# First four tiles normed on VectorE, first queries and scores in halves, shifts ahead of maxima, last routing inside the FFN

**Profiler page.** The page is one execution under the profiler, slowest core; times in us unless marked ns, Lnnn a source line. Parts: engine busy times, 40 slices in busy tenths (PEclk is TensorE's granted clock), DMA queues, the critical chain, the costliest instruction groups (busy, mean ns, idle before and its releaser), DMA issues.

```text
span 722.8 us, 11443 instructions
## 1 busy us (share of the span) xinstructions
PE 697.6 (97%) x4056; PEld 603.8 (84%) x4056; DVE 510.5 (71%) x951; ACT 343.4 (48%) x638; POOL 350.3 (48%) x354
## 2 busy tenths in 40 slices
PE   4899999999999999999999999999998999999998
PEld 4678778887888878887888878888888999999998
DVE  4996676767676688778778688787889455563645
ACT  3655344434534444443443444343547836474653
POOL 5869384754847365762838456573776400000000
PEclk9999999999999999999999999999999999999999
DMA  8001101120012102111111201012032723222111
GB/s 276 20 29 34 52 19 44 34 83 25 30 44 70 51 19 73 34 47 41 49 45 50 71 19 61 31 60 73 17 128 80 258 62 101 88 75 88 44 60 44
DMA packets 32056, 45.69 MB, mean 63 GB/s; under 512 B 3968, under 2 KB 17024, under 8 KB 32000
## 3 DMA queue, kind: packets, MB, share of 16 engines
q1 hardware_dynamic: 31184, 44.38, 19.2%
q10 hardware_dynamic: 816, 0.59, 0.3%
HBM read 31.33 MB, written 13.63 MB: 62 GB/s over the span
## 4 chain that ended last, share of the span: by engine, by line
PE 74%; issue 10%; DVE 7%; POOL 6%; ACT 1%; DMA 1%; POOLq 0%; DVEq 0%; ACTq 0%
PE attn_ps L611 12%; PE attn_ps L613 12%; PE attn_ps L612 11%; PE score_ps L611 10%; PE score_ps L613 10%; PE score_ps L612 9%; POOL pT_lo L551 4%; DVE ring L1142 1%; PE qr_ps L737 1%; PE qr_ps L735 1%; PE qr_ps L736 1%; PE shift_ps L611 1%; PE max_ps L611 1%; PE shift_ps L613 1%; PE max_ps L613 1%
## 5 line engine op out<-in xcount | busy, mean ns | idle before, releaser
L551 POOL TENSOR_TENSOR pT_lo<-ring,pT_hi 128x512 fp32r<-128x512 f32 x163 | 212.9, 1311 | 202.6 <-ACT ring L967 202.0
L966 ACT ACTIVATE pT_hi<-ring 128x512 fp32r<-128x512 f32 x169 | 106.3, 629 | 243.6 <-DVE ring L1244 222.5
L1142 DVE SCALAR_TENSOR_TENSOR ring<-edges_sb,score_ps 128x512 f32<-128x512 uint8 x169 | 115.7, 684 | 105.2 <-PE score_ps L613 96.6
L611 PE MATMUL score_ps<-qT_hi,xnT_hi 128*128 128x512 f32 (+1 forms) x468 | 167.5, 358 | 4.2 <-DVE ring L1142 3.1
L613 PE MATMUL score_ps<-qT_hi,xnT_lo 128*128 128x512 f32 (+1 forms) x468 | 165.8, 354 | 0.0
L612 PE MATMUL score_ps<-qT_lo,xnT_hi 128*128 128x512 f32 (+1 forms) x468 | 165.1, 353 | 0.0
L611 PE MATMUL attn_ps<-pT_hi,xn_hi 128*128 128x512 f32 (+1 forms) x364 | 142.3, 391 | 5.0 <-POOL pT_lo L551 2.4
L613 PE MATMUL attn_ps<-pT_hi,xn_lo 128*128 128x512 f32 (+1 forms) x364 | 137.0, 376 | 0.0
L612 PE MATMUL attn_ps<-pT_lo,xn_hi 128*128 128x512 f32 (+1 forms) x364 | 136.7, 376 | 0.0
L967 ACT ACTIVATE ring<-ring 128x512 f32<-128x512 f32 x169 | 104.1, 616 | 0.0
L611 PEld LDWEIGHTS score_ps<-qT_hi,xnT_hi 128*128 128x128 f32 x468 | 87.9, 188 | 18.4 <-issue 3.0
(11 more groups left out here) (186 smaller groups left out, 1047.1 us busy)
## 6 DMA issues: line engine op xcount, KB each, us to landing
edges_sb<-in_edges SPq DMA_DIRECT2D x26, 256.0 KB, 2.7
xhatT_out<-r_sb SPq DMA_DIRECT2D x26, 256.0 KB, 2.3
edges_sb<-in_edges SPq DMA_DIRECT2D x13, 320.0 KB, 2.9
x<-in_x SPq DMA_DIRECT2D x13, 256.0 KB, 2.7
x_out<-x SPq DMA_DIRECT2D x13, 256.0 KB, 2.0
qT_hi<-xhatT_out SPq DMA_DIRECT2D x13, 256.0 KB, 2.8
qT_lo<-xhatT_out SPq DMA_DIRECT2D x13, 256.0 KB, 3.0
ring<-x_out SPq DMA_DIRECT2D x13, 256.0 KB, 6.2
```

Source lines behind the costliest of these rows:

```text
L551: g.tensor_tensor(pT_lo[:, h % 3], slot(h), pT_hi[:, h % 3], ALU.subtract).then_inc(probs_split, 1)
L611: pe.matmul(out_ps, lhs[0], rhs[0], start=start, stop=False)
L966: a.activation(pT_hi[:, h % 3], slot(h), ACT.Exp, scale=1 / TINY).then_inc(exp_hi_out, 1)
L1142: v.scalar_tensor_tensor(out=slot(s), in0=edges_here, scalar=1.0, in1=score_ps[s % 2][:], op0=ALU.subtract, op1=ALU.add).then_inc(masked, 1)
```

**Starting point.**

- median of 3: 724.74 us (724.55 to 724.88)
- profiled execution: 724.59 us, span 722.8 us
- PE busy: 697.6 us (97%)
- DVE (VectorE) busy: 510.5 us (71%)
- ACT (ScalarE) busy: 343.4 us (48%)
- POOL (GpSimd) busy: 350.3 us (48%)
- chain that ended last: PE 74%, issue 10%, DVE 7%, POOL 6%
- granted TensorE clock: 1.0 throughout

**Reference program.**

```python
def _layernorm(x, eps=1e-05): return (x - mean(x)) / sqrt(var(x) + eps)

# x (3327, 256) fp32, adj (3327, 3327) bool, Wq, Wk, Wv (256, 256)
n = _layernorm(x)
q, k, v = n @ Wq.T, n @ Wk.T, n @ Wv.T
mask = adj.T
attn = where(mask, softmax(where(mask, q @ k.T, -1e30), axis=1), 0)
x = x + attn @ v

# top-2 mixture of 64 experts with one shared FFN of width 1024, capacity 256
n = _layernorm(x)
probs, idx = top_k(softmax(n @ router_w.T), 2)
# an assignment is kept if its rank within its expert is below 256
y = gelu(n @ w1.T + b1) @ w2.T + b2
x = x + sum over the kept assignments of prob * y
```

**Change tried.** The first loads carry two tiles each instead of four, and the loads of Wq and Wk go onto the same queue right behind the first of them. The first four tiles take their mean and variance from an aggregate on VectorE, GpSimd makes the inverse root for two tiles at a time, and VectorE norms all four; the other tiles keep the old way, in groups (4, 8), (8, 12), (12, 18), (18, 22), (22, 26). The second half of the first queries gets its own PSUM tile, and the first score step is done in two halves of the queries, each behind its own split. At some steps (the first of each even half, and two of the last half) VectorE's shift goes ahead of the maximum and the mask. In the last half, the transpose of a normed group is two steps later, its logits come behind a hidden product of the FFN, and the routing of the third batch is done inside the FFN, with results taken ahead of routing.

```diff
-        LOADS = [(m, m + 4) for m in range(0, 16, 4)] + [(m, m + 2) for m in range(16, TILES, 2)]
-        NORMS = [(m, min(m + 4, TILES)) for m in range(0, TILES, 4)]
+
+        LOADS = [(0, 2), (2, 4), (4, 8), (8, 12)] + [(m, m + 2) for m in range(12, 22, 2)] + [(22, TILES)]
+        NORMS = [(4, 8), (8, 12), (12, 18), (18, 22), (22, TILES)]
...
-        X_SLOT = (0, 1, 2, 3, 4, 5, 6, 7, 10, 12, 14, 15)
+        X_SLOT = (0, 1, 2, 3, 4, 5, 7, 9, 11, 13, 15)
...
-        wqk = [slot(i).rearrange("p (k d) -> p k d", k=KC) for i in (11, 13)]
+        wqk = [slot(i).rearrange("p (k d) -> p k d", k=KC) for i in (12, 14)]
...
+        def query_out(blk, part):
+            return q_ps if part == 0 else max_ps[:] if blk == 0 else score_ps[0][:]
...
             load_x(0)
+            sp.dma_start(wqk[0], Wq.rearrange("(k p) d -> p k d", p=P)).then_inc(wqk_in, 16)
+            sp.dma_start(wqk[1], Wk.rearrange("(k p) d -> p k d", p=P)).then_inc(wqk_in, 16)
             load_x(1)
+            load_x(2)
             load_edges(0, 0)
-            load_x(2)
-            load_x(3)
+            for i in range(3, 6):
+                load_x(i)
             load_edges(0, 1)
-            load_x(4)
-            load_x(5)
+            for i in range(6, 8):
+                load_x(i)
             load_edges(0, 2)
-            for i in range(6, len(LOADS)):
+            for i in range(8, len(LOADS)):
                 load_x(i)
+            sp.dma_start(rw_nat, router_wT.rearrange("(k p) e -> p k e", p=P)).then_inc(rw_in, 16)
...
+            for p in range(2):
+                pool.wait_ge(first_var_made, p + 1)
+                pair = slice(2 * p, 2 * p + 2)
+                g.tensor_tensor(rstd1[:, pair], first_var[:, pair], minus_half[:, pair], ALU.pow).then_inc(first_rstd_made, 1)
+            xn_rest(0)
             group_norm(0)
             group_norm(1)
-            xn_rest(0)
-            group_norm(2)
             xn_rest(1)
-            xn_rest(2)
...
-                if s % 4 == 0 and 3 + s // 4 < len(NORMS):
-                    group_norm(3 + s // 4)
-                if u == 3 and b % 2 == 1 and b >= 3:
+                if s in (3, 7, 11):
+                    group_norm(2 + s // 4)
+                if u == 3 and b % 2 == 1 and 3 <= b < HALVES:
...
+                if u == 3 and b == HALVES:
+                    sums_lo((b - 3) // 2)
+                if s % 2 == 1 and 2 + s // 2 < UNITS:
+                    xn_rest(2 + s // 2)
...
             def prep_turn(u):
                 if u < 2:
-                    pe.wait_ge(xn_by_act, u + 1)
-                    pe.wait_ge(xn_by_dve, u + 1)
+                    pe.wait_ge(xn_by_dve, 2 * u + 2)
                 else:
-                    pe.wait_ge(xn_by_act, 2 * u)
+                    pe.wait_ge(xn_by_act, 2 * u - 2)
...
+                if s == 0:
+
+                    for i in range(2):
+                        pe.wait_ge(q_split, i + 1)
+                        cols = slice(i * B, (i + 1) * B)
+                        for k in range(KC):
+                            mm = split_product(score_ps[0][:, cols], (xnT_hi[:, k, 0:P], xnT_lo[:, k, 0:P]),
+                                               (q_wide[0][:, k, cols], q_wide[1][:, k, cols]), k == 0, k == KC - 1)
+                    mm.then_inc(scores_ready, 1)
+                    return
...
             product_a(0)
+            prep_turn(0)
             product_a(1)
-            prep_turn(0)
             prep_turn(1)
             first_queries(0)
             first_queries(1)
-            prep_turn(2)
...
+                if u == 10 and g is not None and b < HALVES:
                     turn_xhat(g)
-                if u == 12 and g is not None:
+                if u == 12 and g is not None and b < HALVES:
                     logits(g)
+                if u == 12 and b == HALVES:
+                    turn_xhat(g)
...
             hidden(0, 2)
+            logits(10)
             hidden(0, 3)
             for t in range(2):
                 attention(12, t)
             for b in range(GROUPS_OF_QUERIES - 1):
                 for p in range(FP):
                     hidden(b + 1, p)
-                if b == 0:
+                if b == 3:
...
-            for m in (0, 2):
-                prep_norm(m)
+            prep_hi(0)
             act.wait_ge(a_ready, KC)
             a.activation(a_hi[:], a_ps, ACT.Copy, scale=TINY).then_inc(a_hi_out, 1)
-            prep_hi(0)
             prep_hi(1)
             xn_high(0)
+            query_hi(0, 0)
+            xn_high(1)
+            query_hi(0, 1)
             for m in (4, 5):
                 prep_norm(m)
-            query_hi(0, 0)
-            query_hi(0, 1)
-            xn_high(1)
-            prep_hi(2)
-            for m in (6, 7):
-                prep_norm(m)
-            xn_high(2)
...
+            def first_stats(p):
+
+                for m in (2 * p, 2 * p + 1):
+                    dve.wait_ge(stats_made, m + 1)
+                    v.bn_aggr(first_moments[:, m], st[:, m]).then_inc(moments_made, 1)
+                dve.wait_ge(moments_made, 2 * p + 2)
+                v.tensor_scalar(first_var[:, 2 * p:2 * p + 2], first_moments[:, 2 * p:2 * p + 2, 1], EPS, None, ALU.add) \
+                    .then_inc(first_var_made, 1)
+
+            def first_norm(p):
+                dve.wait_ge(first_rstd_made, p + 1)
+                for i in range(2):
+                    m = 2 * p + i
+                    v.tensor_scalar(xn(p)[:, i], tokens(p)[:, i], first_moments[:, m, 0:1], rstd1[:, m:m + 1],
+                                    ALU.subtract, ALU.mult).then_inc(xn_by_dve, 1)
...
-            for m in range(4):
-                statistics(m)
-            for m in (1, 3):
-                prep_norm(m)
-            for m in range(4, 8):
-                statistics(m)
+            statistics(0)
+            statistics(1)
+            first_stats(0)
+            statistics(2)
+            statistics(3)
+            first_norm(0)
+            first_stats(1)
+            first_norm(1)
+            prep_lo(0)
             dve.wait_ge(a_hi_out, 1)
             v.scalar_tensor_tensor(out=a_lo[:], in0=a_ps, scalar=TINY, in1=a_hi[:], op0=ALU.mult, op1=ALU.subtract) \
                 .then_inc(a_split, 1)
-            prep_lo(0)
             prep_lo(1)
-            for m in range(8, 12):
+            for m in range(4, 8):
                 statistics(m)
             query_lo(0, 0)
+            for m in range(8, 10):
+                statistics(m)
             query_lo(0, 1)
-            prep_lo(2)
-            for m in range(12, 16):
+            for m in range(10, 12):
...
+                h = s - SHIFT_AT
+                shift_here = 0 <= h < ALL and h % UNITS not in pool_shifts(h // UNITS)
+
+                shift_first = u == 0 and b % 2 == 0 or b == HALVES and u in (0, 2)
+                if shift_here and shift_first:
+                    shift(h)
...
-                for m in (16 + 2 * s, 17 + 2 * s):
+                for m in (12 + 2 * s, 13 + 2 * s) if s < 3 else [15 + s]:
                     if m < TILES:
                         statistics(m)
-                if s == 2:
+                if s == 6:
...
                 i, at = batch_in(b)
-                if i is not None:
+                if i is not None and b < HALVES:
                     route(i, at, u)
...
+            router_lo(10)
             moments(11)
             last_sums_lo()
+            take_logits(10)
             residual(12)
             dve.wait_ge(biases_in, 32)
             for b in range(GROUPS_OF_QUERIES):
                 for p in range(FP):
                     hidden_lo(b, p)
+                if b > 0:
+                    result(b - 1)
+                if b == 0:
+                    route_ties2(2)
+                    route_order2(2)
+                    route_second(2)
+                    route_picks(2)
                 if b == 1:
                     moments(12)
+                if b in (2, 5):
+                    router_lo(11 if b == 2 else 12)
+                if b == 3:
+                    take_logits(11)
+                if b == 4:
                     gate_ranks(2)
                     gate_kept(2)
                     gate_weigh(2)
                     gate_sums(2)
                     gate_inverse(2)
                     gate(2)
-                if b in (2, 5):
-                    router_lo(11 if b == 2 else 12)
-                if b == 3:
-                    take_logits(11)
+                if b == 5:
                     route_best(last - 1)
                     route_shift(last - 1)
-                if b == 4:
                     route_ties(last - 1)
                     route_order(last - 1)
                     route_first(last - 1)
-                if b == 5:
+                if b == 6:
+                    take_logits(12)
```

(92 more changed lines are left out.)

**After the run.** Run time stayed within half a per cent, down by 0.29%.

| | before | after |
|---|---|---|
| median of 20 | 724.63 us (724.07 to 725.49) | 723.17 us (719.34 to 725.0) |
| ratio | | 0.9971, 95% interval 0.996 to 0.9983 |
| profiled execution, its span | 724.59 us, 722.8 us | 724.07 us, 722.3 us |
| PE busy | 697.6 us | 701.1 us |
| DVE, ACT, POOL busy | 510.5, 343.4, 350.3 us | 507.3, 341.2, 345.8 us |

The kernel is faster, by 1.5 us between the medians and not by 6; the ratio in the table is an estimate of its own and puts it at 2.1 us. Two things stand out ahead of any row: TensorE's busy time rose although it multiplies no more columns, and the executions after spread over 5.7 us where those of before spread over 1.4. Their mean granted clock goes with the spread: three of the 20 have a clock of 1.0 and took 719.34, 719.82 and 719.99 us; the others have 0.990 to 0.998 and took 720.55 to 725.0 us.

What follows compares the result with a forecast made beforehand. TensorE was taken to bound the kernel nearly everywhere, so only its idle times could give anything: 724.7 - 2.8 (beginning) - 3.2 (end of the scores) = 718.7 us, with nothing from the middle; range 716.0 to 721.8 us.

Steps and rivals of the forecast that it cites:

- The beginning: First 40 us, TensorE idle 12.75 us: smaller first loads with weights right behind bring scores forward; 2.8 us kept as gain.
- First scores: In the beginning, started at 18.53 us before; estimated some 3.5 to 4 us earlier, not all of which stays.
- The middle: Between 40 and 541 us: TensorE idle 4.42 us at most, so no gain was taken there.
- the shifts first only in the last half: End of the scores: shifts put first shorten waits for probabilities; part of the 3.2 us taken there.
- the six boundaries: Where maxima placed behind shifts might delay TensorE; part of the way to a slower end at about 727 us.
- The end of the scores: The 59 us around the scores' end, TensorE idle 5.07 us: removing waits there was to gain 3.2 us.
- The waits that the prediction named: Late in the scores, TensorE waits 0.9 us for the router's input split and 1.1 us for VectorE's results; most removed.
- Turning the normed tile later: End of the scores: with logits behind a hidden product and routing off VectorE, removes most of the 0.9 and 1.1 us waits.
- the strongest way to a slower kernel: Starved first score steps, delayed maxima and held-up output product would make about 727 us; slower had chance 0.03.
- delayed maxima: At six boundaries, maxima placed behind shifts delay TensorE; part of the slower case of about 727 us.
- starved first score steps: In the beginning, VectorE's added early work and x tiles queued behind weights starve these; part of the about 727 us case.
- deferred routing: Routing put off from the last half holds up an output product; part of the slower case of about 727 us.

**Why the prediction was wrong.**

The forecast was 718.7 us (716.0 to 721.8); measured were 723.17 us. The main cause of the measured outcome: moving the shift ahead of the maximum at the even boundaries earned 5 us, and the new order of the end gave most of it back, through two waits of TensorE of 2.6 and 3.2 us and the lower clock that followed each. With only the shifts moved the kernel took 719.84 us; with the whole change 723.17 us; with the whole change but the two waits shortened, by issuing one store ahead of nine loads and by putting the split of the last attention sums back ahead of the exponentials, 716.16 us.

Point by point:

- The beginning was taken at 2.8 us. First scores came 2.5 us earlier (3.5 to 4 were estimated), and only 0.7 us of that reached the end, at the edge of what can be measured (724.07 against 724.8 us with the beginning alone). The step was right that VectorE would take some back and wrong in how much: between 20 and 45 us VectorE is busy 23.8 of 25 us with the new beginning and 23.6 without it, so it paces that stage either way, and it had been given more to do. The lead was 1.2 us at 45 us and 0.16 us at 83 us. One more group of transposes falls behind 45 us than before, and TensorE waits there 0.3 to 0.5 us longer; how the rest of that microsecond is made up was not tested.
- The middle was taken at nothing, because TensorE's idle time from 40 to 541 us was 4.42 us of 501 and only idle time was thought to give anything. That was the largest gain of the whole change, 5.0 us with the shifts moved alone, and more than the bound of 4.42 us. The premise was wrong: between the first and the last group of maximum transposes the moved shifts took away 2.7 us of idle time and 2.1 us that the profile had booked as busy (486.03 against 483.92 us for the same 2376 matmuls). The prediction priced the shifts first only in the last half, as a way to shorten waits for probabilities, and named the maxima placed behind them as a risk at the six boundaries. The view of waits put only single events of 0.3 to 0.6 us there; the boundary's own cost was in VectorE's row, 1.63 us of standing still ahead of a maximum while a shift was ready, with two stretched operations after it.
- The end of the scores was taken at a gain of 3.2 us. It was a loss: with the old end, new beginning and moved shifts the kernel took 720.34 us, with the new end 723.17 us. The waits that the prediction named (0.9 us for the router's input, 1.1 us for VectorE's results) did go. This is the step that failed: it took waits away from the list and did not ask what would end last in their place. The split of the last attention sums, now behind the exponentials on ScalarE and GpSimd, became a wait of 2.6 us; the prediction did not name this edit at all. Turning the normed tile later, which was priced as a gain, also made the store of that tile later against TensorE: from its issue to the point where TensorE needs the freed buffer's next contents it was 9.6 us before and 5.4 us after, and the store with what follows it (the sums written and split, the logits taken) took 8.6 us (563.00 to 571.61 us), so it became a wait of 3.2 us. A faster TensorE alone does not do that: with the old order of the end and the same lead the store was issued at 559.23 instead of 564.06 us, the distance was 9.5 us, and nothing waited. All edits of the end were put back together there, so the part of the later turn is read from the traces and was not run alone.
- The clock was not in the sum at all. It was 1.0 throughout in the profile of before. After, matmul starts are 0.21 us apart instead of 0.12 for 3.2 us behind the first wait and for 5.7 us behind the second, about 4.5 us of loss. The three executions of 20 that kept a clock of 1.0 took 719.34 to 719.99 us, inside the forecast range, but for other reasons than the sum gave.
- As the strongest way to a slower kernel the prediction named delayed maxima, starved first score steps and deferred routing. None of these is seen to cost time: TensorE has no wait from 600 us on, the boundaries got faster, and between 19 and 50 us its scores wait 1.4 us for the masking where they waited 3.1 us before.

That the low clock behind 535 us belongs to these waits and not to the faster beginning is shown four ways: with the store issued first the second stretch of low clock went and the first stayed; with the sums' split put back the first went and the second stayed; with both edits neither is left from 535 to 600 us; and with the old end the clock is 1.0 in every execution (four with the shifts first, ten without). Apart from that the clock also fell once near 20 us, behind a wait of 1.2 us, in the profiled executions of two kernels with the new beginning (with the store first, and with both edits). Why it holds in some executions of the same program and falls in others stays open.

The length of the store is also shown: its two transfers of 256 KB took 5.6 to 5.8 us to land when issued behind nine loads of 256 KB, and 2.1 to 2.6 us when issued ahead of them. The Trainium skill says that each DMA engine takes up a queue's descriptors in the queue's order (DMA: Bandwidth & Descriptors, Queues, rings and completion order); the two landing times agree with that.

**What to carry to other kernels.**

When a change turns the order of work around to remove a wait, list what else hangs on the work that is now later, above all transfers that free a buffer and sit behind others in one queue, and compare how long they take with how long they have: here a tile turned later left 5.4 us, where before there were 9.6, for a chain of 8.6 us. Busy time of the bounding engine is no floor either: 2.1 of the 4.8 us that the middle gave stood in it. Price a wait of TensorE with the clock behind it, not by its length alone: waits of 2.6 and 3.2 us cost about 4.5 us more in the profiled execution, and the clock was below 1.0 in 17 of 20 executions, so that a spread in the times with a clock below 1.0 is the thing to look for. And look at what a supporting engine does while it waits for the bounding one: an operation that is ready and stands behind that wait can go first, which here was five lines and worth 5 us.

**What the runs showed of the hardware.**

- Idle times of TensorE up to 1.4 us in the stretch from 530 to 600 us (before, and with the old end) left the clock at 1.0; behind 2.6 to 4.1 us in one piece it fell, for 3.2 to 5.7 us. It also fell for some 3.6 us near 20 us behind a wait of 1.2 us, in the profiled executions of two kernels, and stayed at 1.0 behind the same wait in a third. So a short wait is no guarantee.
- VectorE operations whose inputs both lie in SBUF took 1.75 and 1.65 us instead of 0.69 and 0.55 us where GpSimd's operations of 1.30 and 1.55 us ran beside them. The Trainium skill says that such operations and GpSimd's hold one pair of ports in turn, each for a whole instruction (SBUF — State Buffer, SBUF: two separate sides); the four rows agree with that. No kernel here isolated it.
- A store of two transfers of 256 KB took 2.1 to 2.6 us to land ahead of the loads and 5.6 to 5.8 us behind 2.3 MB of loads in the same queue (5.6 to 6.6 us, as medians, in the five other kernels that issue it behind them).
